# A two-direction selective scan on one core: TensorE instead of GpSimd finishes the softplus, B's halves lie in two row groups, and the steps stand in other units

## Chip, cores and metric

One core of one Trainium2 chip. The metric is the device time of one execution in microseconds; it was 964.92 us before the change (median of three runs, 964.48 to 966.71).

## What is computed

The input is x, 8 batches of 1024 positions and 128 channels. Per batch:

```python
xn = layernorm(x)
def scan(x):                       # once forward, once on the reversed sequence
    delta, B, C = split(x @ x_proj.T)          # 32, 16, 16 wide
    delta = softplus(delta @ dt_proj.T + dt_b)
    h[l] = exp(delta * A) * h[l-1] + delta * B * x     # 128 channels x 16 states
    return (h * C).sum(states) + D * x
out = x + (scan(xn) + scan(reversed xn)) * silu(net(xn))   # net: three layers of +1/-1 weights
```

## The kernel before

**Units.** A direction has 128 x 16 states, worked on as 16 tiles of 128 partitions (32 channels times 4 states) by 1024 positions. Such a tile is a *unit*. A batch has 32 units: 0 to 15 forward, 16 to 31 backward. Within a direction unit k belongs to set k // 4 (4 states) and block k % 4 (32 channels). Per unit s the engines do this:

- ScalarE makes the decay exp(delta * A), one PSUM bank per half of 512 positions (`decay_half`, L554). Half k of unit s may be written only when VectorE has scanned half k of unit s - 1.
- VectorE makes the input term u * B into the ring `h` of 8 (`input_term`, L807), except in five units of each direction, where GpSimd does it from `B_sb`, three units ahead (L488). Those are `GPSIMD_UNITS` (L48).
- VectorE scans the two halves (L829).
- GpSimd multiplies by C into `ch` (`times_C`, L501).
- TensorE copies B of a set onto all partitions of PSUM (`replicate_B`, L923, every fourth unit, once VectorE is done with the last set) and sums four units over the states into y (`sum_states`, L934).

VectorE's order within unit s is: input term of s, second half of s - 1, first half of s, then the steps written for s.

**Copies by DMA.** `d_rep` and `u_rep` hold delta and u with each channel on four partitions. A block of 32 channels takes four DMAs (`spread_block`, L308). SyncE issues every DMA of the kernel, in one hand-written order (L402 to L430): at each unit it may wait for what a copy reads or for its buffer, and whatever comes later stands behind. C and B of a set come out of DRAM (`bc_rows`) by `load_C` and `load_B` (L331). `B_sb` has one buffer, so B of a set is loaded only after GpSimd's last input term of the set before. B and C of a direction get to DRAM with `store_bc` (L326).

**The rest of a batch** is woven between the units by hand. The table `body` (L83) has 40 steps of TensorE into two PSUM banks, `work`, in turn: step p may start only when step p - 2 has been taken out (`bank_free`, L296). Each entry says in which units TensorE issues its matmuls (second field) and in which unit ScalarE, or VectorE for "log" and "u", takes the result (third field). A half such as 16.5 means between ScalarE's two decays. `U` is 32, so U + 3 is unit 3 of the following batch. `AT` (L100) places all else: statistics and normalisation of the next batch, `exp_of`, the SiLU, SyncE's loads and stores. The steps are "turn" (transposing xn), "delta", "BC", "net0" to "net2", "log", "u" (xn again for delta * x) and "store".

**Softplus** of a direction, as max(z, 0) + log(1 + exp(-|z|)), goes through five places:

1. "delta": ScalarE takes |z| into `ez` and max(z, 0) into `pos` (L572, L573). `pos` shares its memory with `u`, so ScalarE first waits until the u of the other direction has been copied (L570).
2. `exp_of` (L615): ScalarE turns `ez` into exp(-|z|), and writes 1 - e/2 into `small`. `small` shares its memory with `delta`, so ScalarE waits for the delta copies (L623).
3. `small_log1p` (L474): GpSimd makes e(1 - e/2).
4. "log": ScalarE writes log(1 + e) into a `work` bank, half by half (L630); VectorE takes the larger of the two values into `small` (`log1p`, L790).
5. `softplus` (L479): GpSimd adds `small` and `pos` into `delta`, and only then may SyncE copy delta and VectorE make u (L796).

```python
pool.tensor_tensor(delta[:], small[:], pos[:], ALU.add).then_inc(delta_ready, 1)          # L479
after(sp, bx_gpsimd_ready, by_gpsimd(pb, s) + 1)                                          # L356
rows = slice(2 * S * d, 2 * S * (d + 1))                                                  # L918
last = pe.matmul(B_rep[:, cols(half)], select[rows, t, :], bc[rows, cols(half)],          # L923
```

## Time and profile before

| | |
|---|---|
| median of three runs | 964.92 us |
| time of the profiled execution | 969.2 us |
| its span | 967.4 us |
| busy: VectorE, GpSimd | 91%, 90% |
| busy: TensorE, ScalarE | 84%, 63% |
| chain that ended last | TensorE 42%, VectorE 16%, issue 14%, ScalarE 12%, SyncE's queue 7%, GpSimd 4% |

Busy times are those of whole instructions. A wait is put down to the engine whose signal came last. Two instructions of VectorE overlap a little at their ends, so starts, not durations, add up.

### The profile page before, as it was taken

To read this page: it belongs to the slowest core of one execution; us is meant where nothing else is said; L and a number is where in the kernel's file an instruction comes from. 1 tells how busy PE (TensorE), PEld (TensorE's weight loads), DVE (VectorE), ACT (ScalarE), POOL (GpSimd) and SP (SyncE) were. 2 spreads that over 40 slices of the span, in tenths; PEclk is the share of its full clock that TensorE was granted. 3 is DMA by queue.
4 is the path that set the end of the run, shared out by engine and by line. 5 is a ranking of instruction groups with operands and counts; after the bars stand their busy time and mean duration, and the time that the engine had idled before them with its cause. 6 is when DMAs were issued, how large, how long until landed. Compare 5 with 4: busy or idle time off the path is not lost.

```text
span 967.4 us, 11247 instructions
## 1 busy us (share of the span) xinstructions
PE 815.7 (84%) x2550; PEld 300.5 (31%) x2550; DVE 879.3 (91%) x921; ACT 612.9 (63%) x977; POOL 866.1 (90%) x417
## 2 busy tenths in 40 slices
PE   6998977979779796997979887897977989789764
PEld 4332322423233232332324332233323323233221
DVE  5789899999999899998999989999899989999994
ACT  5557666576674757657665676656676576764552
POOL 3389998999989998999989999899898999989994
PEclk8798999999899798998979999898999979999887
DMA  2627446473755738455483654747355472755730
GB/s 51 197 77 206 143 137 189 136 212 97 193 161 145 201 96 232 138 138 166 138 245 102 172 166 139 205 135 194 115 167 164 141 228 71 199 161 134 200 94 22
DMA packets 70912, 147.59 MB, mean 153 GB/s; under 512 B 12648, under 2 KB 38120, under 8 KB 70896
## 3 DMA queue, kind: packets, MB, share of 16 engines
q1 hardware_dynamic: 70896, 147.42, 53.9%
q8 instruction: 5, 0.08, 0.0%
q14 instruction: 11, 0.09, 0.0%
HBM read 76.07 MB, written 6.29 MB: 85 GB/s over the span
## 4 chain that ended last, share of the span: by engine, by line
PE 42%; DVE 16%; issue 14%; ACT 12%; SPq 7%; POOL 4%; DMA 4%; DVEq 1%; ACTq 0%; POOLq 0%
PE work L964 16%; DVE h L829 11%; PE B_rep L923 7%; SPq L308 6%; PE y L934 6%; ACT decay L554 5%; PE work L971 3%; PE work L956 3%; DVE h L807 2%; ACT x_in L611 2%; POOL ch L501 2%; PE work L952 2%; DMA d_rep<-delta 2%; PE work L976 1%; PE work L981 1%
## 5 line engine op out<-in xcount | busy, mean ns | idle before, releaser
L829 DVE TENSOR_TENSOR_SCAN h<-decay,h 128x512 f32<-128x512 f32 x512 | 616.9, 1240 | 42.5 <-ACT decay L554 34.6
L501 POOL TENSOR_TENSOR ch<-h,C_rep 128x1024 f32<-128x1024 f32 x256 | 599.3, 2360 | 26.6 <-DVE h L829 24.8
L554 ACT ACTIVATE decay<-d_rep,neg_A 128x512 f32<-128x512 f32 x512 | 346.6, 687 | 178.4 <-DVE h L829 154.2
L964 PE MATMUL work<-h,w 128*128 128x512 f32 x512 | 249.4, 629 | 41.9 <-ACT bc L580 32.2
L488 POOL TENSOR_TENSOR h<-u_rep,B_sb 128x1024 f32<-128x1024 f32 x80 | 188.8, 2360 | 55.5 <-DMA u_rep<-u 32.0
L807 DVE TENSOR_TENSOR h<-u_rep,B_rep 128x1024 f32<-128x1024 f32 x176 | 211.7, 1203 | 9.1 <-PE B_rep L923 8.6
L964 PEld LDWEIGHTS work<-h,w 128*128 128x128 f32 x512 | 95.7, 197 | 189.7 <-issue 160.0
L934 PE MATMUL y<-ch,gather 128*32 128x512 f32 x1024 | 130.7, 630 | 14.8 <-POOL ch L501 14.8
L923 PE MATMUL B_rep<-bc,select 32*128 32x512 f32 x256 | 129.3, 625 | 3.1 <-ACT bc L580 3.1
L960 PE MATMUL work<-xnT,w 128*128 128x512 f32 x128 | 82.7, 755 | 32.5 <-ACT h L582 30.7
L584 ACT ACTIVATE h<-work,s_net 128x512 f32<-128x512 f32 x64 | 43.8, 684 | 70.7 <-PE work L964 70.4
L923 PEld LDWEIGHTS B_rep<-bc,select 32*128 32x128 f32 x256 | 43.1, 187 | 88.8 <-issue 82.1
L971 PE MATMUL work<-h,w 128*128 128x512 f32 x128 | 60.8, 608 | 2.6 <-ACT h L584 2.5
L934 PEld LDWEIGHTS y<-ch,gather 128*32 128x32 f32 x1024 | 27.8, 115 | 110.5 <-issue 88.4
L582 ACT ACTIVATE h<-work,sign 128x512 f32<-128x512 f32 x64 | 42.9, 673 | 23.9 <-PE work L960 23.9
L956 PE MATMUL work<-xnT,w_delta 128*128 128x512 f32 x64 | 43.3, 791 | 6.4 <-ACT xnT L562 5.1
L960 PEld LDWEIGHTS work<-xnT,w 128*128 128x128 f32 x128 | 25.1, 224 | 72.4 <-ACT h L582 37.3
L950 PE MATMUL work<-ident,x_in 128*128 128x128 f32 x64 | 17.2, 421 | 29.4 <-ACT x_in L611 28.4
L474 POOL TENSOR_TENSOR delta<-delta,ez 128x1024 f32<-128x1024 f32 x15 | 35.3, 2355 | 3.8 <-ACT delta L625 3.8
L958 PE MATMUL work<-xnT,w_bc 128*128 128x512 f32 x64 | 35.3, 633 | 0.5 <-ACT u L573 0.5
L479 POOL TENSOR_TENSOR delta<-delta,u 128x1024 f32<-128x1024 f32 x15 | 35.4, 2357 | 0.0
L952 PE MATMUL work<-xnT,ident 128*128 128x512 f32 x60 | 30.9, 618 | 4.7 <-ACT gate L587 4.7
(95 smaller groups left out, 486.7 us busy)
## 6 DMA issues: line engine op xcount, KB each, us to landing
C_rep<-bc_rows SPq DMA_DIRECT2D x64, 512.0 KB, 4.5
B_sb<-bc_rows SPq DMA_DIRECT2D x64, 512.0 KB, 4.9
d_rep<-delta SPq DMA_DIRECT2D x248, 128.0 KB, 3.1
u_rep<-u SPq DMA_DIRECT2D x248, 128.0 KB, 2.8
x_in<-in_x SPq DMA_DIRECT2D x8, 512.0 KB, 4.2
x_res<-in_x SPq DMA_DIRECT2D x8, 512.0 KB, 5.5
out<-x_res SPq DMA_DIRECT2D x16, 256.0 KB, 2.3
bc_rows<-bc SPq DMA_DIRECT2D x16, 128.0 KB, 2.0
```

The source lines that it names most:

```text
L308: eng.dma_start(rep[r:P:SL, slot, :], source[g * CH:(g + 1) * CH, :]).then_inc(loaded[slot], 16)
L488: pool.tensor_tensor(h[:, s % NH, :], u_rep[:, slot, :], B_sb[:], ALU.mult)\
L501: pool.tensor_tensor(ch[:, s % NCG, :], h[:, s % NH, :], C_rep[:, t % RING, :], ALU.mult)\
L554: act.activation(decay[:, k, :], d_rep[:, slot, steps(s, k)[1]], ACT.Exp, scale=neg_A[:, d, at:at + 1])\
L807: dve.tensor_tensor(h[:, s % NH, :], u_rep[:, slot, :], B_rep[:], ALU.mult).then_inc(bx_ready, 1)
L829: dve.tensor_tensor_scan(into, a, into, initial, ALU.mult, ALU.add).then_inc(scanned[k], 1)
L923: last = pe.matmul(B_rep[:, cols(half)], select[rows, t, :], bc[rows, cols(half)], start=True, stop=True)
L934: last = pe.matmul(y[g * CH:(g + 1) * CH, cols(half)], gather[:], ch[:, m % NCG, cols(half)], start=False, stop=(s == UNITS - 1), skip_gro ...
L956: last = pe.matmul(dst[:], w_delta[:, arg, :], xnT[:, cols(half)], start=True, stop=True)
L960: last = pe.matmul(dst[:], w0[:, arg * P:(arg + 1) * P], xnT[:, cols(half)], start=True, stop=True)
L964: last = pe.matmul(dst[:], w1[:, t, arg * P:(arg + 1) * P], h1[:, t, :], start=(t == 0), stop=(t == FM - 1))
L971: last = pe.matmul(dst[:], w2[:, t, :], h2[:, t, :], start=(t == 0), stop=(t == FM - 1))
```

## The change

1. Softplus: `small` and `pos` get memory of their own. In a "log" step ScalarE still writes log(1 + e) into the bank. TensorE then adds `pos` onto it with an identity matmul (new entry in its second field), and VectorE's `log1p` writes delta itself. GpSimd's `softplus` is gone. The waits for the copies move from ScalarE (L570, L623) to VectorE (`delta_copied`, `u_copied`).
2. `bc` holds the two halves of B and C on 32 partitions each, side by side. `replicate_B`'s two matmuls so read different row groups. `store_bc` is two DMAs.
3. `B_sb` has two buffers, so `load_B` waits for the set before the last.
4. GpSimd's input terms are 3, 7, 10, 11, 15 instead of 3, 7, 11, 14, 15, and `body` and `AT` place the steps elsewhere.

The diff, cut (`start`, which mirrors it for the first batch, and SyncE's `first_batch` are left out; there B's second set is loaded ahead of x):

```diff
-    GPSIMD_UNITS = (3, 7, 11, 14, 15)
+    GPSIMD_UNITS = (3, 7, 10, 11, 15)
...
-        (0, (9, 10, 11, 11), (9,), "net1", 2, 0), (0, (9, 10, 11, 11), (11,), "net1", 3, 0),
-        (0, (12,), (11,), "u", 1, 0), (0, (12,), (11,), "u", 1, 1), (0, (12,), (12,), "net0", 1, 1),
-        (0, (12, 13, 14, 15), (13,), "net2", 0, 0), (0, (15,), (13.5,), "net0", 0, 1),
-        (0, (15,), (14.5,), "net0", 2, 1), (1, (16,), (16,), "turn", 0, 0), (0, (16,), (16.5,), "net0", 3, 1),
-        (1, (16,), (16.5,), "turn", 0, 1), (1, (16,), (17,), "delta", 0, 0), (1, (16,), (17.5,), "delta", 0, 1),
-        (0, (16, 18, 20, 21), (20.5,), "net1", 0, 1), (0, (19, 20, 20, 21), (20.5,), "net1", 1, 1),
-        (1, (21,), (21,), "BC", 0, 0), (1, (), (21, 21), "log", 0, 0), (0, (21, 22, 23, 25), (24,), "net1", 2, 1),
-        (1, (22,), (22,), "BC", 0, 1), (1, (), (24, 24), "log", 0, 1), (0, (24, 25, 25, 25), (25,), "net1", 3, 1),
-        (1, (25,), (26,), "u", 0, 0), (0, (25, 26, 28, 30), (27,), "net2", 0, 1), (1, (31,), (28.5,), "net0", 0, 0),
-        (1, (30,), (27,), "u", 0, 1), (1, (31,), (30,), "net0", 1, 0), (1, (31,), (31,), "net0", 2, 0),
-        (1, (U,), (31.5,), "net0", 3, 0), (1, (U,), (U + 0.5,), "delta", 1, 0), (1, (U,), (U + 1,), "BC", 1, 0),
-        (1, (U + 3,), (U + 3,), "delta", 1, 1), (1, (U + 1, U + 1, U + 4, U + 6), (U + 4.5,), "net1", 0, 0),
-        (1, (U + 4,), (U + 5.5,), "BC", 1, 1), (0, (U + 6,), (U + 5.5,), "store", 0, 0),
-        (0, (U + 7,), (U + 6,), "store", 0, 1), (1, (), (U + 5.5, U + 6), "log", 1, 0),
-        (1, (), (U + 6, U + 7), "log", 1, 1), (1, (U + 8, U + 8, U + 8, U + 8), (U + 8,), "net1", 1, 0)]
+        (0, (9, 10, 10, 10), (10,), "net1", 2, 0), (0, (9, 10, 10, 10), (10.5,), "net1", 3, 0),
+        (0, (10,), (10,), "u", 1, 0), (0, (10,), (11,), "u", 1, 1), (0, (11, 12, 13, 14), (12,), "net2", 0, 0),
+        (0, (14,), (12.5,), "net0", 1, 1), (0, (14,), (13.5,), "net0", 0, 1), (0, (14,), (14.5,), "net0", 2, 1),
+        (1, (17,), (17,), "turn", 0, 0), (0, (17,), (17,), "net0", 3, 1), (1, (17,), (17.5,), "turn", 0, 1),
+        (1, (19,), (18.5,), "delta", 0, 0), (1, (19,), (19.5,), "delta", 0, 1),
+        (0, (20, 20, 20, 21), (20,), "net1", 0, 1), (1, (21,), (21,), "BC", 0, 0),
+        (0, (21, 21, 22, 22), (22,), "net1", 1, 1), (0, (21, 21, 22, 22), (23,), "net1", 2, 1),
+        (1, (24,), (23, 23), "log", 0, 0), (1, (24,), (23, 23), "log", 0, 1), (1, (24,), (24,), "BC", 0, 1),
+        (0, (24, 25, 26, 26), (25,), "net1", 3, 1), (1, (26,), (25,), "u", 0, 0),
+        (0, (26, 26, 27, 29), (28,), "net2", 0, 1), (1, (30,), (28,), "net0", 0, 0), (1, (30,), (28,), "u", 0, 1),
+        (1, (30,), (30,), "net0", 1, 0), (1, (30,), (30.5,), "net0", 2, 0), (1, (U,), (31.5,), "net0", 3, 0),
+        (1, (U + 1,), (31.5,), "delta", 1, 0), (1, (U + 1,), (U + 2,), "BC", 1, 0),
+        (1, (U + 2,), (U + 1,), "delta", 1, 1), (0, (U + 4,), (U + 5,), "store", 0, 0),
+        (1, (U + 2, U + 4, U + 5, U + 6), (U + 5,), "net1", 0, 0), (1, (U + 6,), (U + 5,), "BC", 1, 1),
+        (0, (U + 6,), (U + 6,), "store", 0, 1), (1, (U + 7,), (U + 6, U + 6), "log", 1, 0),
+        (1, (U + 7,), (U + 6, U + 7), "log", 1, 1), (1, (U + 8, U + 8, U + 8, U + 8), (U + 8,), "net1", 1, 0)]
...
-        statistics=9, aggregate=11, rough_rstd=12, inverse=12, normalise=(15.5, 16), exp_0=19, small_0=19,
-        store_bc_0=21, softplus_0=24, silu=28, gate_y=U + 3, exp_1=U + 4,
-        small_1=U + 3, skip_term=U + 5, softplus_1=U + 7, store_bc_1=U + 2, load_delta_0=(25, 27, U, U + 1),
-        load_delta_1=(9, 12, 17, 17), load_u_0=(26, 27, 27, 28), load_u_1=(12, 11, 12, 14), 
-        load_residual=21, load_x=26, store=U + 4, set_ahead=3, sum=4)
+        statistics=9, aggregate=10, rough_rstd=10.5, inverse=10, normalise=(13, 15), exp_0=21, small_0=21,
+        store_bc_0=25, silu=29, gate_y=U + 2, exp_1=U + 4,
+        small_1=U + 4, skip_term=U + 4, store_bc_1=U + 3, load_delta_0=(28, 25, 30, U),
+        load_delta_1=(12, 11, 14, 16), load_u_0=(28, 29, 28, 29), load_u_1=(13, 12, 13, 13), 
+        load_residual=16, load_x=24, store=U + 5, set_ahead=3, sum=3)
...
-        small, pos = delta, u
-        bc = sb("bc", [P, L])
+        small = sb("small", [D, L])
+        pos = sb("pos", [D, L])
+        bc = sb("bc", [P, BANK])
...
-        B_sb = sb("B_sb", [P, L])
+        B_sb = sb("B_sb", [P, RING, L])
...
+        log_ready = sem("log_ready")
...
-        B_sb_loaded = sem("B_sb_loaded")
+        B_sb_loaded = [sem(f"B_sb_loaded{n}") for n in range(RING)]
...
+        def bc_part(d, half):
+
+            n = HALVES * d + half
+            return slice(2 * S * n, 2 * S * (n + 1))
+
...
-                return {"delta": z_taken, "BC": bc_ready, "log": log1p_ready, "u": u_ready}[step], \
+                return {"delta": z_taken, "BC": bc_ready, "log": delta_ready, "u": u_ready}[step], \
...
+        def delta_copied(eng, b, d):
+
+            for g in range(BLOCKS):
+                after(eng, d_rep_loaded[slot_of(D_TWICE, 1 - d, g)],
+                      16 * SL * (times_loaded(D_TWICE, b, 0, g) if d else times_loaded(D_TWICE, b - 1, 1, g)))
+            after(eng, u_ready, HALVES * (2 * b + d))
+
+        def u_copied(eng, b, d):
+
+            for g in range(BLOCKS):
+                after(eng, u_rep_loaded[slot_of(U_TWICE, 1 - d, g)],
+                      16 * SL * (times_loaded(U_TWICE, b, 0, g) if d else times_loaded(U_TWICE, b - 1, 1, g)))
+
...
-                sp.dma_start(bc_rows[d], bc[2 * S * d:2 * S * (d + 1), :]).then_inc(bc_stored, 16)
+                for half in range(HALVES):
+                    sp.dma_start(bc_rows[d, :, cols(half)], bc[bc_part(d, half), :]).then_inc(bc_stored, 16)
...
-                    after(sp, delta_ready, 2 * b + d + 1)
+                    after(sp, delta_ready, HALVES * (2 * b + d + 1))
...
-                pb, s = (b, m - 1) if m else (b - 1, UNITS - 1)
+                pb, s = (b, m - BLOCKS - 1) if m > BLOCKS else (b - 1, UNITS + m - BLOCKS - 1)
...
-                spread_set(B_sb[:], d, t * SL, B_sb_loaded)
+                spread_set(B_sb[:, t % RING, :], d, t * SL, B_sb_loaded[t % RING])
...
-            def softplus(b, d):
-
-                after(pool, log1p_ready, HALVES * (2 * b + d + 1))
-                pool.tensor_tensor(delta[:], small[:], pos[:], ALU.add).then_inc(delta_ready, 1)
-
             def input_term(b, s):
...
-                after(pool, B_sb_loaded, 16 * (SETS * (2 * b + d) + t + 1))
+                after(pool, B_sb_loaded[t % RING], 16 * (SETS // RING * (2 * b + d) + t // RING + 1))
...
-                pool.tensor_tensor(h[:, s % NH, :], u_rep[:, slot, :], B_sb[:], ALU.mult)\
+                pool.tensor_tensor(h[:, s % NH, :], u_rep[:, slot, :], B_sb[:, t % RING, :], ALU.mult)\
...
-                    after(pool, bc_stored, 16 * (2 * b + d + 2))
+                    after(pool, bc_stored, 16 * HALVES * (2 * b + d + 2))
...
-                    if s == AT["softplus_0"] and following:
-                        softplus(i + 1, 0)
...
-                    if s == AT["softplus_1"] and following:
-                        softplus(i + 1, 1)
...
-                    after(act, delta_ready, phase)
+                    after(act, delta_ready, HALVES * phase)
...
-                    if half == 0:
-                        for g in range(BLOCKS):
-                            after(act, u_rep_loaded[slot_of(U_TWICE, 1 - arg, g)],
-                                  16 * SL * (times_loaded(U_TWICE, b, 0, g) if arg else times_loaded(U_TWICE, b - 1, 1, g)))
...
-                    after(act, bc_stored, 16 * (2 * b + arg - 1))
-                    rows = slice(2 * S * arg, 2 * S * (arg + 1))
-                    act.copy(bc[rows, cols(half)], src[rows, :]).then_inc(bc_ready, 1)
+                    after(act, bc_stored, 16 * HALVES * (2 * b + arg - 1))
+                    rows = bc_part(arg, half)
+                    act.copy(bc[rows, :], src[rows, :]).then_inc(bc_ready, 1)
...
-                after(act, u_ready, HALVES * phase)
-                for g in range(BLOCKS):
-                    after(act, d_rep_loaded[slot_of(D_TWICE, 1 - d, g)],
-                          16 * SL * (times_loaded(D_TWICE, b, 0, g) if d else times_loaded(D_TWICE, b - 1, 1, g)))
+                after(act, delta_ready, HALVES * phase)
...
-                act.activation(work[bank][:], ez[:, cols(half)], ACT.Ln, bias=1.0).then_inc(work_full[bank], 1)
+                act.activation(work[bank][:], ez[:, cols(half)], ACT.Ln, bias=1.0).then_inc(log_ready, 1)
...
-                dve.tensor_tensor(delta[:], small[:], pos[:], ALU.add).then_inc(delta_ready, 1)
-                dve.wait_ge(delta_ready, 1)
+                dve.tensor_tensor(delta[:], small[:], pos[:], ALU.add).then_inc(delta_ready, HALVES)
+                dve.wait_ge(delta_ready, HALVES)
...
-            def log1p(phase, half, bank, use):
-
-                after(dve, small_ready, phase + 1)
+            def log1p(b, d, half, bank, use):
+
+                after(dve, small_ready, 2 * b + d + 1)
...
-                dve.scalar_tensor_tensor(out=small[:, cols(half)], in0=work[bank][:], scalar=-LOG_SLACK,
-                                         in1=small[:, cols(half)], op0=ALU.add, op1=ALU.max).then_inc(log1p_ready, 1)
+                if half == 0:
+                    delta_copied(dve, b, d)
+                dve.scalar_tensor_tensor(out=delta[:, cols(half)], in0=work[bank][:], scalar=-LOG_SLACK,
+                                         in1=small[:, cols(half)], op0=ALU.add, op1=ALU.max).then_inc(delta_ready, 1)
             def delta_times_x(b, d, half, bank, use):
-                after(dve, delta_ready, 2 * b + d + 1)
+                after(dve, delta_ready, HALVES * (2 * b + d + 1))
...
+                if half == 0:
+                    u_copied(dve, b, d)
...
-                rows = slice(2 * S * d, 2 * S * (d + 1))
...
-                    last = pe.matmul(B_rep[:, cols(half)], select[rows, t, :], bc[rows, cols(half)],
-                                     start=True, stop=True)
+                    rows = bc_part(d, half)
+                    last = pe.matmul(B_rep[:, cols(half)], select[rows, t, :], bc[rows, :], start=True, stop=True)
...
+                elif step == "log":
+                    after(pe, log_ready, HALVES * (2 * b + arg - 1) + half + 1)
+                    last = pe.matmul(dst[:], ident[:], pos[:, cols(half)], start=False, stop=True,
+                                     skip_group_check=True)
```

## Rows read from the trace of the kernel before

**Rows 1.** Page, part 1: busy us, share of the span, instructions.
```profile
PE 815.7 (84%) x2550; PEld 300.5 (31%) x2550; DVE 879.3 (91%) x921; ACT 612.9 (63%) x977; POOL 866.1 (90%) x417
```

**Rows 2.** Groups by line and form: busy us, mean ns | idle before, releasers.
```profile
L829 DVE TENSOR_TENSOR_SCAN h<-decay,h 128x512 f32<-128x512 f32 x512 | 616.9, 1240 | 42.5 <-ACT decay L554 34.6
L501 POOL TENSOR_TENSOR ch<-h,C_rep 128x1024 f32<-128x1024 f32 x256 | 599.3, 2360 | 26.6 <-DVE h L829 24.8
...
L923 PE MATMUL B_rep<-bc,select 32*128 32x512 f32 x256 | 129.3, 625 | 3.1 <-ACT bc L580 3.1
...
L479 POOL TENSOR_TENSOR delta<-delta,u 128x1024 f32<-128x1024 f32 x15 | 35.4, 2357 | 0.0
...
L790 DVE SCALAR_TENSOR_TENSOR delta<-work,delta 128x512 f32<-128x512 f32 x30 | 19.9, 666 | 0.0
```

**Rows 3.** Stretches from one batch's first scan to the next's: us, then busy of each engine.
```profile
34.80:150.90 116.10, 101.31 (x289) 35.82 (x288) 107.31 (x111) 77.82 (x125) 104.92 (x50) 0.91 0.53 150
...
380.70:496.50 115.80, 98.78 (x314) 36.01 (x312) 108.48 (x113) 76.02 (x121) 108.14 (x52) 0.93 0.57 161
...
843.90:952.20 108.30, 85.67 (x278) 29.94 (x276) 101.15 (x91) 62.43 (x92) 101.63 (x45) 0.90 0.48 138
```

**Rows 4.** Waits of VectorE in 380.7 to 496.5: us, times, longest.
```profile
DVE h L829 <- ACT decay L554: 3.9, 6, 1.0
DVE h L807 <- PE B_rep L923: 1.4, 3, 0.6
DVE u L796 <- PE work L952: 0.9, 1, 0.9
```

**Rows 5.** Waits of GpSimd in the same stretch.
```profile
POOL h L488 <- DMA B_sb<-bc_rows: 3.8, 1, 3.8
POOL ch L501 <- DVE h L829: 2.7, 3, 1.4
```

**Rows 6.** VectorE in order of time, 438 to 455: start, us, [idle before].
```profile
442.20 1.28 DVE L829 TENSOR_TENSOR_SCAN h<-decay,h 128x512 f32<-128x512 f32 x1 [0.67 <-ACT decay L554]
...
448.52 3.73 DVE L829 TENSOR_TENSOR_SCAN h<-decay,h 128x512 f32<-128x512 f32 x3 [0.57 <-ACT decay L554]
...
452.82 1.22 DVE L807 TENSOR_TENSOR h<-u_rep,B_rep 128x1024 f32<-128x1024 f32 x1 [0.58 <-PE B_rep L923]
```

**Rows 7.** VectorE in order of time, 380 to 397.
```profile
384.98 1.22 DVE L829 TENSOR_TENSOR_SCAN h<-decay,h 128x512 f32<-128x512 f32 x1 [0.76 <-ACT decay L554]
...
389.54 3.73 DVE L829 TENSOR_TENSOR_SCAN h<-decay,h 128x512 f32<-128x512 f32 x3 [1.04 <-ACT decay L554]
...
394.97 1.22 DVE L807 TENSOR_TENSOR h<-u_rep,B_rep 128x1024 f32<-128x1024 f32 x1 [0.59 <-PE B_rep L923]
```

**Rows 8.** ScalarE in order of time, 380 to 386.
```profile
383.01 0.69 ACT L572 ACTIVATE ez<-work,bias_dt 128x512 f32<-128x512 f32 x1 [1.48 <-DMA u_rep<-u]
```

**Rows 9.** SyncE's DMA issues in order of time, 365 to 391.
```profile
366.55 2.42 SPq L308 DMA_DIRECT2D u_rep<-u  x4
...
372.35 8.21 SPq L308 DMA_DIRECT2D u_rep<-u  x12
380.68 0.55 SPq L331 DMA_DIRECT2D C_rep<-bc_rows  x1
...
382.00 5.66 SPq L308 DMA_DIRECT2D d_rep<-delta  x8
```

**Rows 10.** Waits of SyncE in 380.7 to 496.5.
```profile
SPq L308 <- POOL delta L479: 16.8, 2, 10.9
```

**Rows 11.** TensorE in order of time, 380 to 395.
```profile
385.59 3.78 PE L964 MATMUL work<-h,w 128*128 128x512 f32 x4 [4.43 <-ACT bc L580]
...
391.00 1.94 PE L934 MATMUL y<-ch,gather 128*32 128x512 f32 x16
392.87 1.98 PE L923 MATMUL B_rep<-bc,select 32*128 32x512 f32 x4
```

**Rows 12.** A stretch of TensorE alone: us, busy, granted clock, DMA share, GB/s.
```profile
384.20:391.10 6.90, 5.51 (x10) 0.51 0.89 295
```

More of the change, by code:

```diff
@@ L113, in build_scan_and_gate @@
         (1, (U + 4,), (U + 4,), "BC", 1, 0), (1, (U + 5, U + 5, U + 5, U + 5), (U + 5,), "net1", 0, 0),
-        (1, (U + 6,), (U + 6,), "BC", 1, 1), (1, (), (U + 7, U + 7), "log", 1, 0),
-        (1, (), (U + 7, U + 7), "log", 1, 1), (1, (U + 8, U + 8, U + 8, U + 8), (U + 8,), "net1", 1, 0)]
+        (1, (U + 6,), (U + 6,), "BC", 1, 1), (1, (U + 7,), (U + 7, U + 7), "log", 1, 0),
+        (1, (U + 7,), (U + 7, U + 7), "log", 1, 1), (1, (U + 8, U + 8, U + 8, U + 8), (U + 8,), "net1", 1, 0)]
     end = [step for step in body if step[0] == 0]
@@ L387, in first_batch @@
                 store_bc(0, 0)
-                after(sp, delta_ready, 1)
+                after(sp, delta_ready, HALVES)
                 spread_block(sp, d_rep, delta, slot_of(D_TWICE, 0, 2), 2, d_rep_loaded)
@@ L397, in first_batch @@
                 spread_set(C_rep[:, 1, :], 0, S + SL, C_rep_loaded[1])
+                spread_set(B_sb[:, 1, :], 0, SL, B_sb_loaded[1])
                 load_x(1)
[L399 to L400 removed]
             def units(i, now=True, following=True, more=True):
@@ L854, in units @@
                         if step == "log":
-                            log1p(2 * b + arg, half, bank, use)
+                            log1p(b, arg, half, bank, use)
                         if step == "u":
```

8 lines of the change are left out of this document (3 added, 5 removed).

## The prediction

> **What bounds it.** The page's busy shares, read first, name two engines at some 90%, VectorE and GpSimd, with TensorE at 84% behind them [rows 1]: no engine bounds the kernel alone. So I cut the trace at each batch's first scan. Seven batches take 114.1 to 116.1 us, 115.7 on average (34.8 to 843.9, over 7), the last 108.3 [rows 3]. In the batch from 380.7, GpSimd runs 32 products with C, 10 input terms, 2 first steps and 2 last steps of the softplus, 46 x 2.36 = 108.6 us [rows 2]. VectorE's own work is what is left of the batch once its waits are taken off. These are 3.9 + 1.4 + 0.9 = 6.2 us [rows 4], so 115.8 - 6.2 = 109.6 us. Two engines with 109.6 and 108.6 us of work share a period of 115.8.
>
> Who waits for whom decides. None of VectorE's waits ends on GpSimd [rows 4]; GpSimd waits 3.8 us for B_sb and 2.7 us for scans [rows 5]. So GpSimd is not the pacemaker: **VectorE with its 6.2 us of waits sets the time**, and 109.6 us is the floor as long as its work stays. The change takes no work from VectorE (22 input terms, 64 scans, 4 log1p, 4 u as before). It can win its waits, at most 6.2 x 7 + some 6 in the last batch = 49 us. I took them one by one.
>
> **The change, wait by wait.**
> (a) Four waits for decays between 442 and 449, the first 0.67 and the last 0.57 us, and 3.9 less the two of (c) and (d), 2.1, in all [rows 4, 6, 7]. ScalarE there does both normalise halves, two turns and two deltas between units 15.5 and 17.5, beside its decays. The new places are 13 and 15 (normalise), 17 and 17.5 (turn), 18.5 and 19.5 (delta). I take 1.8 of the 2.1 as won; the delta at 18.5 falls before unit 19, in which GpSimd makes the input term and VectorE leaves ScalarE one instruction less of time: 0.3 stays.
> (b) 0.58 us for B_rep at unit 20 [rows 6], and 0.2 more at another set (1.4 less this one and (e)'s) [rows 4]. TensorE now copies B before net1's block and does so faster, see (g): won.
> (c) 0.76 us at unit 1 [rows 7]. ScalarE stood 1.48 us in "delta" of direction 1 for the u copies [rows 8], because pos lay in u; the decay stood behind it. With memory of its own this wait goes. VectorE takes it over at its "u" step of unit 10, where the copies are long there: won.
> (d) 1.04 us at unit 2 [rows 7]: the block-2 delta copy came late. SyncE was issuing without a pause: 4 DMAs of u from 366.55, 12 more from 372.35, C at 380.68, the delta blocks from 382.00 [rows 9]. From u's readiness to C that was 14.1 us, with 4 delta DMAs and x between. In the new order delta's two first blocks are asked for before u, so only 16 u DMAs stand between: 16 x 0.68 = 10.9 us (8.21 / 12 from [rows 9]). But u's second half moves from unit 27 to 28, a unit of 109.6 / 32 = 3.4 us less the 0.9 us wait of (f), so the net is 3.2 - 2.5 = 0.7 us earlier. I keep 0.5 of the 1.04.
> (e) 0.59 us for B_rep at unit 4 [rows 7]: TensorE came late, after a pause of 4.43 us and 6.9 us at half clock [rows 11, 12]. That may come back: 0.3 kept.
> (f) 0.9 us in u [rows 4]: the net2 block before it is spread over units 26 to 29, and u asked for at 28: won.
> Of 6.2 us, 1.1 stay.
>
> (g) **New work on TensorE.** Four additions of pos, each two matmul records like half a copy of B (256 records for 64 copies of two halves); a record takes 625 ns and the next starts (1.98 - 0.62) / 3 = 0.45 us after it [rows 2, 11], so 0.9 us each, 3.6 us a batch. It is paid back by B's halves. Now the 4 records of a copy run one after another, 1.98 us, while 16 records on four column groups take 1.94 us, four at a time [rows 11]. If row groups act like column groups, a copy takes 1.1 us, and the batch's eight 8 x 0.9 = 7.2 us less; if not, nothing. I take 7.2, by the nearest row. Either end lies beside VectorE's work (98.8 us of TensorE's 115.8 [rows 3]), so both cost nothing in the sum; if TensorE is what is late, the worse end is 3.6 us more a batch and I count it under the rivals. The Trainium skill (TensorE: Matmul & The Clock Gate, Part 3: Packing small matmuls) agrees that matmuls on different row groups overlap, but adds that matmuls start strictly in program order; with two passes to a matmul the halves would then overlap in one of two slots only, and a copy would save 0.45 us, not 0.9. The 16 records of y starting four at a time speak against that reading. The sum is the same by both.
>
> (h) **The new wait.** VectorE's log1p now waits for TensorE, which waits for ScalarE. In direction 0 all sits in unit 23, whose input term is GpSimd's. After the scan that lets it, ScalarE does a decay, net1 and two logs, about 0.65 + 0.65 + 0.6 + 0.6 us (estimates from ScalarE's 0.69 us instruction of the same size [rows 8], of which some 0.05 overlaps), and TensorE's 0.9 + 0.2 follows. VectorE gets there after two scans, 2.5 us. The first sum is ready at 3.0, the second at 3.9: waits of 0.5 and, behind the first log1p, 0.3 to 0.4 us. Bounds: 0, if TensorE's part were free, as the log steps of before never waited (idle 0.0 at L790 [rows 2]), and 4.43, the longest pause of TensorE shown [rows 11]. I take 0.9, nearest to the first. Behind log1p stand unit 24's input term and the second scan of 23. In direction 1 (units 6 and 7) TensorE has done its store step; 0. On ScalarE, unit 6 (store, two logs, 1.6 us ahead of GpSimd's unit 7): 0.4.
>
> (i) **Off the path.** GpSimd loses 2 x 2.36 = 4.7 us, to 103.9; nobody waited for its product, so it counts for nothing by itself. Delta is ready a GpSimd queue earlier: SyncE stood 16.8 us in the batch for it [rows 10], covered by SyncE's slack; if that cover went it would show as (d). The second B buffer ends GpSimd's 3.8 us wait only in part, as SyncE's order, not the buffer, was late; VectorE never waited for that either. The second store_bc DMA is one more issue of SyncE, at most 0.68 us [rows 9], twice. In 10 and 11 GpSimd's terms come back to back as 14 and 15 did: 0. store_bc of direction 1 waits for unit 5's BC with C and B of set 2 behind it, needed by GpSimd in unit 7, as before in 8.
>
> **Sum.** 109.6 + 1.1 + 0.9 + 0.4 = 112.0, against 115.8: 3.8 us a batch, 26.6 in seven. Of the last batch's waits (108.3 us for work that lacks the next batch's) I take 1.4. So 28 us off the profiled execution's 969.2: 941. That one lies 4.3 above the median; I take the saving off the median: 964.9 - 28 = **937 us**.
>
> **Rivals.**
> - *Waits form again* (25%): the steps were moved all over, and half of the 6.2 us comes back somewhere, TensorE late by its 3.6 us among it. 109.6 + 3.1 + 0.9 = 113.6, 2.2 x 7 = 15: 950 us. For it: 98.8 us of TensorE in 115.8 leaves it little room.
> - *The seam at half clock* (9%, slower): TensorE pauses before skip_term, now for gate_y at unit 2. Behind it stand skip, store, three of net1 and BC, 14 records x 0.45 and 8 transposes of a quarter of the columns (0.45 / 4) = 7.2 us, and ScalarE waits for BC in unit 5 with the decays behind it. At full clock that leaves 1 to 2 us to spare; at half clock it is 7.2 late, 5.4 past a spare of 1.8. 109.6 + 2.4 + 5.4 = 117.4, so 1.6 x 7 = 11: 976 us. It decides from 3.8 us of lateness on. A pause of 4.43 us was followed by 6.9 us at clock 0.51, which is the lower of 1.2 and 2.4 GHz [rows 11, 12]. The same page of the Trainium skill (section HAM oscillation — how this bites in real kernels) says that waits between bursts of matmuls bring the half rate back; by that rule this rival is the likelier outcome, and this trace shows such a stretch at this very seam. I stay at 9%, as work there has slack and the stretches seen are short.
> - *Nothing moves* (5%): what GpSimd is spared was slack, and the waits merely change places: 965 us.
> - *All waits go* (6%): 965 - 49 = 917 us.
>
> **Numbers.** The forecast has 55%. 922 to 957 holds it and the first rival, 80%. A measurement tells 0.2%, 2 us, from no change: faster 0.55 + 0.25 + 0.06 = 0.86, same 0.05, slower 0.09.
>
> **What would show it.** Right: batches of 111 to 113 us; GpSimd at 104 us of work in them, still named by no wait of VectorE; no decay wait at units 16 to 18 and 1; a wait of log1p for TensorE under 1 us at unit 23; four B_rep records in about 1.1 us. Wrong: VectorE waiting for GpSimd's product, B_rep waits at unit 4 or 8 of over 1 us, a longer stretch at half clock behind gate_y, or SyncE issuing the block-2 copy of delta later than before relative to the scans.

## The result, and the profile after

The changed kernel takes **955.13 us** (median of four runs, 953.61 to 958.19), the one before 965.82 beside it (964.48 to 969.12): a ratio of 0.9888, 95% interval 0.9852 to 0.9924. That is 10.7 us faster, where 28 were forecast; the time lies within the stated 922 to 957, near its upper end. The profiled execution took 955.04 us, span 953.2. That of before took 969.2, which is 3.4 above its median here, so the profiles differ by 14.2 us and the medians by 10.7.

Page of the changed kernel, part 1:

```profile
PE 783.7 (82%) x2610; PEld 276.5 (29%) x2610; DVE 873.1 (92%) x921; ACT 610.2 (64%) x977; POOL 832.0 (87%) x402
```

Its stretches from one batch's first scan to the next's (columns as in [rows 3]): the first batch, one of the middle and the last:

```profile
34.80:150.50 115.70, 95.53 (x299) 32.52 (x298) 106.82 (x111) 78.72 (x127) 101.11 (x48) 0.96 0.52 152
...
491.70:604.70 113.00, 94.60 (x321) 32.88 (x320) 107.47 (x113) 75.66 (x121) 103.29 (x49) 0.95 0.57 165
...
830.60:938.20 107.60, 83.13 (x279) 27.82 (x278) 100.93 (x91) 61.28 (x90) 98.87 (x43) 0.86 0.45 138
```

Seven batches take 113.7 us on average, (830.6 - 34.8) / 7, against 115.6 before, (843.9 - 34.8) / 7 [rows 3]: 13.3 us in all, 0.7 more in the last batch and 0.2 behind it, the 14.2 of the profiles. Between the two middle batches GpSimd's work fell by 4.8 us, TensorE's by 4.2 although it does four additions more. Waits of VectorE in the batch from 491.7 (us, times, longest):

```profile
DVE delta L797 <- PE work L961: 2.2, 2, 1.6
DVE h L816 <- PE B_rep L932: 1.5, 1, 1.5
DVE h L838 <- ACT decay L566: 1.0, 1, 1.0
DVE h L838 <- DVE stats L724: 0.2, 1, 0.2
```

These are 4.9 us where the forecast had 2.4, and none of them stood in the batch of before in this place [rows 4]: the decay waits of units 16 to 18 and of unit 1, the u wait and the B_rep waits at units 4 and 20 are gone, and others have come. What is left of the batch without them, VectorE's own pace, is 113.0 - 4.9 = 108.1 us (109.6 before). VectorE in order of time, with the three largest of them in brackets:

```profile
534.18 1.22 DVE L816 TENSOR_TENSOR h<-u_rep,B_rep 128x1024 f32<-128x1024 f32 x1 [1.51 <-PE B_rep L932]
...
559.69 1.22 DVE L838 TENSOR_TENSOR_SCAN h<-decay,h 128x512 f32<-128x512 f32 x1 [1.00 <-ACT decay L566]
...
575.29 1.37 DVE L797 SCALAR_TENSOR_TENSOR delta<-work,small 128x512 f32<-128x512 f32 x2 [1.62 <-PE work L961]
```

The first is unit 12, the second unit 19, the last unit 23.

One batch is not the whole. In the six batches between the first and the seventh start of `gate`, an instruction that VectorE has once a batch (162.60 to 855.51 us before, 159.89 to 839.57 after), a batch falls from 115.5 to 113.3 us, the waits in it from 6.1 to 5.3, and the rest from 109.4 to 108.0. So the waits gave 0.8 us a batch, where 3.8 were forecast, and 1.4 came from VectorE's pace, from which the forecast expected nothing.

TensorE at units 11 to 12 and at unit 23:

```profile
528.95 1.12 PE L964 MATMUL work<-xnT,ident 128*128 128x512 f32 x2 [1.64 <-ACT h L592]
530.00 1.92 PE L942 MATMUL y<-ch,gather 128*32 128x512 f32 x16
531.86 1.12 PE L983 MATMUL work<-h,w 128*128 128x512 f32 x2
532.91 1.13 PE L932 MATMUL B_rep<-bc,select 32*128 32x512 f32 x4
...
570.96 1.92 PE L942 MATMUL y<-ch,gather 128*32 128x512 f32 x16
572.82 1.13 PE L932 MATMUL B_rep<-bc,select 32*128 32x512 f32 x4
573.87 1.98 PE L961 MATMUL work<-pos,ident 128*128 128x512 f32 x4
```

The waits at units 12 and 23 come from here. Ahead of unit 12, TensorE stood 1.64 us until ScalarE had taken net1 out of its bank (now at unit 10.5). Three things then stood in TensorE's order ahead of the B copy: the second half of u's transposes, the sum over states, and net2's first matmul. At unit 23 the additions come after the sum (1.92 us) and the B copy. And the copy itself is what was hoped for: 4 records in 1.13 us, against 1.98 [rows 11]. The groups say the same over the kernel:

```profile
L932 PE MATMUL B_rep<-bc,select 32*128 32x512 f32 x256 | 73.7, 651 | 19.2 <-DVE h L816 16.0 <-ACT bc L588 3.2
...
L961 PE MATMUL work<-pos,ident 128*128 128x512 f32 x60 | 31.2, 645 | 4.1 <-ACT work L635 4.1
...
L797 DVE SCALAR_TENSOR_TENSOR delta<-work,small 128x512 f32<-128x512 f32 x30 | 20.5, 685 | 17.0 <-PE work L961 16.0 <-issue 1.0
```

A record takes no less than before (651 ns, 625 before), but 256 of them now cover 73.7 us instead of 129.3 [rows 2]. The 30 log1p, which never waited before, wait 16.0 us for the additions. GpSimd's waits in the same batch show what became of its 4.8 us:

```profile
POOL ch L517 <- DVE h L838: 6.8, 6, 2.2
POOL h L504 <- DMA B_sb<-bc_rows: 2.3, 1, 2.3
```

It waits 6.8 us for scans, against 2.7, and 2.3 for B_sb, against 3.8 [rows 5].

### The profile page after: what moved, and what is told of

It reads as the page before. It is cut to its first block, busy times and chain, and to the rows that moved or that the text cites. A ratio compares the mean times of both kernels' runs of the same rounds, so it can differ in the third digit from the quotient of the medians.

```text
span 953.2 us, 11393 instructions
## 1 busy us (share of the span) xinstructions
PE 783.7 (82%) x2610; PEld 276.5 (29%) x2610; DVE 873.1 (92%) x921; ACT 610.2 (64%) x977; POOL 832.0 (87%) x402
## 4 chain that ended last, share of the span: by engine, by line
PE 24%; issue 21%; DVE 20%; POOL 15%; ACT 9%; SPq 6%; DMA 3%; DVEq 1%; POOLq 1%; ACTq 0%
DVE h L838 16%; POOL ch L517 11%; PE work L976 8%; SPq L316 6%; PE y L942 6%; ACT decay L566 4%; DMA B_sb<-bc_rows 3%; PE B_rep L932 3%; POOL h L504 2%; PE work L968 2%; DVE h L816 1%; PE work L961 1%; DVE stats L724 1%; PE work L970 1%; DVEq L24 1%
## 5 line engine op out<-in xcount | busy, mean ns | idle before, releaser
L976 PE MATMUL work<-h,w 128*128 128x512 f32 x512 | 238.5, 614 | 21.5 <-ACT pos L581 21.5
L816 DVE TENSOR_TENSOR h<-u_rep,B_rep 128x1024 f32<-128x1024 f32 x176 | 210.6, 1197 | 14.3 <-PE B_rep L932 14.2
L942 PE MATMUL y<-ch,gather 128*32 128x512 f32 x1024 | 147.7, 702 | 20.1 <-POOL ch L517 20.1
L976 PEld LDWEIGHTS work<-h,w 128*128 128x128 f32 x512 | 94.1, 192 | 153.1 <-issue 131.7
L932 PE MATMUL B_rep<-bc,select 32*128 32x512 f32 x256 | 73.7, 651 | 19.2 <-DVE h L816 16.0
L972 PE MATMUL work<-xnT,w 128*128 128x512 f32 x128 | 69.6, 639 | 13.4 <-ACT h L590 6.9
L983 PE MATMUL work<-h,w 128*128 128x512 f32 x128 | 67.2, 638 | 5.1 <-ACT h L592 5.1
L932 PEld LDWEIGHTS B_rep<-bc,select 32*128 32x128 f32 x256 | 19.7, 188 | 75.2 <-issue 45.5
L968 PE MATMUL work<-xnT,w_delta 128*128 128x512 f32 x64 | 35.8, 664 | 3.6 <-ACT h L590 3.4
L972 PEld LDWEIGHTS work<-xnT,w 128*128 128x128 f32 x128 | 21.4, 192 | 52.3 <-ACT h L590 24.9
L797 DVE SCALAR_TENSOR_TENSOR delta<-work,small 128x512 f32<-128x512 f32 x30 | 20.5, 685 | 17.0 <-PE work L961 16.0
L983 PEld LDWEIGHTS work<-h,w 128*128 128x128 f32 x128 | 21.5, 193 | 49.3 <-issue 37.8
```

What stands on the lines that cost most here:

```text
L816: dve.tensor_tensor(h[:, s % NH, :], u_rep[:, slot, :], B_rep[:], ALU.mult).then_inc(bx_ready, 1)
L942: last = pe.matmul(y[g * CH:(g + 1) * CH, cols(half)], gather[:], ch[:, m % NCG, cols(half)], start=False, stop=(s == UNITS - 1), skip_gro ...
L968: last = pe.matmul(dst[:], w_delta[:, arg, :], xnT[:, cols(half)], start=True, stop=True)
L972: last = pe.matmul(dst[:], w0[:, arg * P:(arg + 1) * P], xnT[:, cols(half)], start=True, stop=True)
L976: last = pe.matmul(dst[:], w1[:, t, arg * P:(arg + 1) * P], h1[:, t, :], start=(t == 0), stop=(t == FM - 1))
L983: last = pe.matmul(dst[:], w2[:, t, :], h2[:, t, :], start=(t == 0), stop=(t == FM - 1))
```

## The experiments

My theory after this reading: the gain that is missing went into two new waits of VectorE for TensorE (units 12 and 23), GpSimd's relief is worth nothing, and the row groups' worth is small, as TensorE lies beside VectorE. The rival: TensorE's time is itself what VectorE's waits follow, so the row groups carry the gain and the rest of the change costs. Each kernel was timed in alternation with the kernel before, which gave 966.3 to 967.8 us. The changed kernel itself, again:

> The changed kernel itself, as the mark for the three beside it. Both theories: 953 to 956 us, with the waits of VectorE in a steady batch as in its profile (4.9 us: 1.6 + 0.6 in log1p, 1.5 for B_rep at unit 12, 1.0 for a decay at unit 19).

Measured 955.86 us, ratio 0.9883 [0.9845, 0.9921]. It is what the next runs stand against. In the edits below, of a line of `body` only the entries that change are shown.

**The additions ahead of the B copy.** In `body` of the changed kernel:

```diff
-        (1, (24,), (23, 23), "log", 0, 0), (1, (24,), (23, 23), "log", 0, 1),
+        (1, (23,), (23, 23), "log", 0, 0), (1, (23,), (23, 23), "log", 0, 1),
```

> TensorE's additions of direction 0 stand in its unit 23 instead of 24, so ahead of the copy of B. Theory (log1p's wait at unit 23 is TensorE's order: the additions stand behind the copy): log1p waits 0.4 to 0.6 us instead of 1.6, at most 0.4 of it comes back as a wait for B_rep at unit 24; 0.7 us a batch, 5 us in all, 950. Rival (VectorE, ScalarE and TensorE hang in one loop, so a wait that is taken away comes up at the next joint): log1p waits less but the time stays within 2 us of the changed kernel.

950.95 us, 0.9836 [0.9797, 0.9874]. The batch from 490.5 has

```profile
DVE h L816 <- PE B_rep L932: 1.8, 2, 1.5
DVE delta L797 <- PE work L961: 1.4, 2, 0.8
```

The wait at unit 23 halved (longest 0.8), and B's at unit 12 stayed. The four runs took 950.18 to 952.67 us, those of the changed kernel beside them 953.94 to 956.50. So the order of TensorE's steps is a cause of the wait at unit 23.

**net2 behind the B copy**, for unit 12:

```diff
-        (0, (11, 12, 13, 14), (12,), "net2", 0, 0)
+        (0, (12, 12, 13, 14), (12,), "net2", 0, 0)
```

> The first matmul of net2, half 0, stands in unit 12 behind the copy of B instead of in unit 11 ahead of it. Theory (the 1.5 us at unit 12 is TensorE being late by what stands ahead of the copy): the wait falls by the 0.9 to 1.1 us of that matmul to 0.4 to 0.6; 7 us in all, 948. Rival (the wait comes up again at the next joint): within 2 us of the changed kernel.

949.88 us, 0.9819 [0.978, 0.9857]. Batch from 489.4:

```profile
DVE delta L797 <- PE work L961: 2.2, 2, 1.6
DVE h L838 <- ACT decay L566: 1.7, 2, 1.0
DVE h L816 <- PE B_rep L932: 0.4, 1, 0.4
```

1.1 us of B's wait went and 0.7 of decay waits came. Over the kernel 6.0 us are won (949.02 to 950.50 in four runs), more than the waits of this one batch account for; between the first and the seventh `gate` a batch takes 112.6 us, against 113.3.

**One row group**, the halves one after another, in the changed kernel (ScalarE's copy into `bc` and the two stores are fitted to it, not shown):

```diff
-        bc = sb("bc", [P, BANK])
+        bc = sb("bc", [P, L])
...
-                    rows = bc_part(d, half)
-                    last = pe.matmul(B_rep[:, cols(half)], select[rows, t, :], bc[rows, :], start=True, stop=True)
+                    rows = slice(2 * S * d, 2 * S * (d + 1))
+                    last = pe.matmul(B_rep[:, cols(half)], select[rows, t, :], bc[rows, cols(half)], start=True,
+                                     stop=True)
```

> Only the row groups undone: both halves of B and C on the same 32 partitions, the copy's matmuls one after another; two store DMAs stay. Theory (TensorE is late at units 12 and 23 with the copy ahead of log or input term): each of these waits grows by the 0.9 us, 1.5 to 2 us a batch, 11 to 15 us in all, 966 to 970, so the row groups carry as much as the whole measured gain. Rival (of the prediction: the copy lies beside VectorE's work): within 2 us of the changed kernel.

**986.77 us**, 1.0204 [1.0165, 1.0244]: 31 us more than the changed kernel, and slower than before. In the batch from 393.0:

```profile
393.00:509.20 116.20, 103.38 (x321) 36.80 (x320) 107.51 (x111) 75.59 (x122) 103.47 (x50) 0.93 0.55 160
```

```profile
DVE delta L797 <- PE work L962: 3.6, 2, 3.0
DVE h L816 <- PE B_rep L932: 2.3, 1, 2.3
DVE h L838 <- ACT decay L566: 1.7, 2, 1.0
```

TensorE has 8.8 us more of work in a batch, and VectorE waits 5.9 us for it instead of 3.7. This fell outside both theories' numbers and turned me to the rival.

**The row groups alone**, on the kernel before (the `bc` layout, the two stores and `rows = bc_part(d, half)` of the change, nothing else):

> The kernel before with B's halves in two row groups and nothing else. Theory (row groups only shorten what TensorE is late with; before, VectorE waited 1.4 us a batch for B_rep and 0.9 for u, and nothing else hung on the copy): at most 2.3 us a batch goes, 1 to 1.5 likely, 7 to 11 us in all, 955 to 959. Rival (the row groups are the whole gain, the other parts nothing): 10 to 12 us, as much as the full change, with GpSimd's softplus still there.

**946.01 us**, 0.9778 [0.975, 0.9806]. One part alone gives 21 us, twice the whole change and more than either side of this run's forecast allowed. VectorE's only wait in the batch from 374.3, and the copy:

```profile
DVE h L835 <- ACT decay L560: 3.8, 7, 1.0
```

```profile
385.24 1.13 PE L929 MATMUL B_rep<-bc,select 32*128 32x512 f32 x4
```

The waits for B_rep and for u [rows 4] went without a step being moved: they were TensorE's lateness. Over six batches 5.6 us of waits for u became none, and 7.6 us for B_rep became 2.6. And in the chain of work that ended last TensorE has 13% of the span here, where it had 42% before.

**The copy made twice**: the same kernel, its faster copy repeated so that it takes the old time again:

```diff
-                for half in range(HALVES):
+                for half in (*range(HALVES), *range(HALVES)):
```

> b1_before_row_groups (946) with the two matmuls of each copy of B made twice, so that a copy takes TensorE 2 us as in the kernel before, in the new layout. Theory (the 21 us are TensorE's time ahead of the steps that stand behind the copy): all comes back, 964 to 969. Rival (something else in the layout, such as BC's shorter rows or the two store DMAs, gives part): 950 to 960.

971.34 us, 1.0047 [1.0025, 1.007], 5 us above the kernel before it and 2 above what was expected.

```profile
466.62 1.99 PE L929 MATMUL B_rep<-bc,select 32*128 32x512 f32 x8
```

```profile
DVE h L835 <- ACT decay L560: 4.5, 7, 1.3
DVE h L813 <- PE B_rep L929: 1.0, 2, 0.8
DVE u L802 <- PE work L957: 0.9, 1, 0.9
```

With 1.99 us a copy all of the gain is gone, and the waits for B_rep and u are back. So the gain is TensorE's time; the new layout and the second store, which this kernel keeps, show no gain of their own.

**GpSimd busy again**: 960 columns of idle product at unit 24 and at unit 7 of the next batch, in the changed kernel:

```diff
+        idle = sb("idle", [P, 960])
...
+            def extra():
+                pool.tensor_tensor(idle[:], idle[:], idle[:], ALU.mult)
...
+                    if s in (24, UNITS + 7) and following:
+                        extra()
```

> The changed kernel with a multiplication of 128x960 by GpSimd on a tile of its own in the two places of the old softplus, 2.2 us each. Theory (GpSimd has slack and paces nothing): within 2 us of the changed kernel, its idle time down by 4.4 us a batch. Rival (what GpSimd was spared is the gain): 4.4 us a batch back, 31 us, 986.

956.35 us, 0.9897 [0.9868, 0.9925], as the changed kernel. GpSimd does 106.7 instead of 103.3 us of work in the batch from 492.4 and its waits for scans shrink by as much:

```profile
POOL ch L522 <- DVE h L845: 3.5, 3, 2.2
```

So 3.4 of the 4.8 us that GpSimd was spared were handed back at no cost: they are slack.

**The new parts in the old units**: all of the change but `body`, `AT` and GPSIMD_UNITS; TensorE adds at units 21 and 25, and at 6 and 7, and direction 0's second log1p stands at 25 instead of 24.

> All of the change but the new units: body, AT and GPSIMD_UNITS as before, the additions put where they fit (units 21, 25, 38, 39), the second log1p of direction 0 one unit later. Theory (the crowd on ScalarE at units 15.5 to 18 is placement, the u wait and the copies are the parts): the decay waits of 2.1 us at 16 to 18 stay, those at unit 1 and for B_rep go, log1p waits 1 to 2 us: 955 to 965. Rival (the parts carry the gain, the units nothing): 950 to 956.

**1014.43 us**, 1.0502 [1.0472, 1.0532]: 49 us above the highest time expected. The two longest of VectorE's waits in the batch from 397.6, which takes 120.8 us:

```profile
DVE h L837 <- ACT decay L565: 6.9, 8, 2.3
DVE u L804 <- PE work L963: 3.2, 1, 3.2
```

The additions need steps made for them. Which of the old steps they collide with was not taken apart.

**Built up from the row groups.** To price the other parts I added them one by one: memory of their own for `small` and `pos`, softplus still GpSimd's; then two B buffers; then all the new units, still with GpSimd's softplus. The edits are the change's own lines, except that GpSimd's `softplus` now waits for the delta copies; in the third the "log" steps lose TensorE's part:

```diff
-        (1, (24,), (23, 23), "log", 0, 0), (1, (24,), (23, 23), "log", 0, 1),
+        (1, (), (23, 23), "log", 0, 0), (1, (), (23, 23), "log", 0, 1),
...
+                    if s == 23 and following:
+                        softplus(i + 1, 0)
```

> The kernel before with the row groups (946) and, besides, small and pos in memory of their own, the waits for the copies moved to GpSimd's last softplus step and VectorE's u step; softplus still ends on GpSimd, units as before. Theory (these waits held ScalarE at unit 1 and 2, where VectorE still loses 0.5 us a batch): 2 to 4 us less, 942 to 944. Rival (the copies are late for the decays anyway): within 1 us of 946.

> The kernel of b3_own_memory with two buffers for B_sb. Theory (no wait of VectorE ends on GpSimd or on B_sb, SyncE only gets past load_B earlier): within 1.5 us of b3_own_memory. Rival (SyncE is late with the delta copies because it stands at load_B): 3 us less or more.

> The changed kernel with the softplus ended by GpSimd again (in its units 23 and 39), all else as changed: row groups, own memory, two buffers, new units. Theory now (the additions on TensorE make VectorE wait for TensorE, 1.6 + 0.6 us a batch, and push u and net2 back, 1.5 more): 2.2 to 3 us a batch less than the changed kernel, 15 to 21 us, 935 to 940. Rival (the new units carry the loss, not the additions): 950 to 955. A second rival: GpSimd's step comes too late for u at unit 25, 1 to 4 us a batch more: 955 to 980.

944.1 [0.9727, 0.9797], 944.68 [0.9726, 0.9788] and 950.22 us [0.9792, 0.985]. Own memory is worth 1.9 us, which is within the intervals, the second buffer nothing, and the new units cost 5.5 us in place of a gain. The three largest of VectorE's waits in two batches of the third, from 489.4 to 714.7:

```profile
DVE h L824 <- POOL ch L523: 3.0, 2, 1.5
DVE h L846 <- ACT decay L576: 2.4, 3, 1.8
DVE h L846 <- POOL h L510: 1.2, 2, 0.6
```

Here VectorE waits for GpSimd, 4.2 us in two batches; in the changed kernel it does not. These units may suit a GpSimd that is spared the softplus, but no run tests that. And still this kernel is faster than the changed one, by 955.86 - 950.22 = 5.6 us: that is what the additions on TensorE cost, less what sparing GpSimd the softplus gives. The 15 to 21 us expected of it did not come; the time is that of the first rival.

**Four moves at once.** On the changed kernel: the two moves above, ScalarE takes direction 0's first delta at 19 instead of 18.5 (for the decay wait at unit 19), and direction 1's additions stand one unit earlier.

```diff
-        (1, (19,), (18.5,), "delta", 0, 0)
+        (1, (19,), (19,), "delta", 0, 0)
...
-        (1, (U + 7,), (U + 6, U + 6), "log", 1, 0), (1, (U + 7,), (U + 6, U + 7), "log", 1, 1)
+        (1, (U + 6,), (U + 6, U + 6), "log", 1, 0), (1, (U + 6,), (U + 6, U + 7), "log", 1, 1)
```

> The changed kernel with four steps moved: the two moves of e1 and e2, the first delta of direction 0 taken at unit 19 instead of 18.5, the additions of direction 1 in TensorE's unit 6 instead of 7. Theory (four waits with four causes, each TensorE's or ScalarE's order): 0.7 + 0.9 + 0.9 + 0.5 = 3.0 us a batch, 21 us in all, 935. Rival (the loop has other joints close behind): 943 or more.

948.63 us, 0.9799 [0.9766, 0.9831]; 935 was expected of four moves, and two of them had given 5 and 6 alone. Waits in the batch from 378.0:

```profile
DVE delta L797 <- PE work L961: 1.1, 1, 1.1
DVE h L816 <- PE B_rep L932: 1.1, 3, 0.4
DVE h L838 <- ACT decay L566: 0.8, 3, 0.3
DVE h L838 <- DVE stats L724: 0.2, 1, 0.2
```

Of 4.9 us of waits 3.2 are still there, in more and smaller pieces. And what is left of the batch without them is 490.1 - 378.0 - 3.2 = 108.9 us, where the changed kernel had 108.1: 0.8 of the 1.7 us won was given back in VectorE's own pace. Four moves are not told from one of them by these times (948.63 against 949.88 and 950.95). Then this kernel with a sixth input term for GpSimd in each direction, `GPSIMD_UNITS = (3, 7, 10, 11, 14, 15)`, so that its slack is used:

> e6_four_moves with a sixth input term per direction on GpSimd (unit 14), so that the time the change frees there is used. Theory (GpSimd was only spared slack; handed VectorE's work it turns into time): VectorE's work falls by 2 x 1.1 us a batch, GpSimd's rises by 2 x 2.36 to 108.6 us as before the change; 2.2 x 8 = 18 us less, 931. Rival (units without VectorE's input term leave ScalarE too little time, or GpSimd becomes what VectorE waits for): 942 or more, with new waits for decays at units 13 to 15 or for GpSimd.

946.38 us, 0.9791 [0.9765, 0.9817], where 931 would have been the whole of VectorE's relief. The two largest waits in the batch from 374.5:

```profile
DVE h L838 <- ACT decay L566: 2.5, 4, 1.2
DVE delta L797 <- PE work L961: 1.1, 1, 1.1
```

The relief came and was spent again: without its 5.4 us of waits in all this batch is 486.8 - 374.5 - 5.4 = 106.9 us, 2.0 less than 108.9, but the waits rose from 3.2. The decays, 0.8 in all before, now take 2.5, of which 0.83 stands at unit 14 and 1.21 at unit 30, the two that changed hands: with an input term less, VectorE reaches the next scan before ScalarE has its decay. And on the own-memory kernel, whose steps are those of before, direction 0's deltas later, for the decay waits there:

```diff
-        (1, (16,), (17,), "delta", 0, 0), (1, (16,), (17.5,), "delta", 0, 1),
+        (1, (16,), (17.5,), "delta", 0, 0), (1, (16,), (18.5,), "delta", 0, 1),
```

> b3_own_memory (944.1) with the two deltas of direction 0 taken at units 17.5 and 18.5 instead of 17 and 17.5. Theory (the waits of 0.7, 0.7 to 1.7 and 0.6 us at 16 to 18 are a crowd on ScalarE, worked off one step later): 1 us a batch less, 7 us, 937. Rival (the crowd is normalise and turn, not delta): within 2 us of 944.

956.4 us, 0.9899 [0.9867, 0.9931]: 12 us worse than the 944.1 it was made from. In the batch from 377.7 the decay waits are 2.2 us, against 3.1 in the own-memory kernel's batch from 373.4, but its one B_rep wait of 0.5 us has become 2.2:

```profile
DVE h L823 <- PE B_rep L939: 2.2, 1, 2.2
```

Last, the new units with GpSimd's softplus, net2's move and direction 0's first delta at 19:

> The kernel of b5_gpsimd_softplus_new_units with net2 behind the copy of B (as e2) and the first delta taken at unit 19. Theory: another 1.1 + 0.9 us a batch less, 10 to 14 us below b5_gpsimd_softplus_new_units. Rival (as e6_four_moves showed, moves don't add up): less than half of that.

**943.0 us**, 0.9746 [0.9704, 0.9789], the best median; its interval and the own-memory kernel's, 0.9727 to 0.9797, overlap, so the two can't be told apart. It is 7.2 us below the kernel without the two moves, where 10 to 14 were expected. All three of the best have the row groups and leave the softplus to GpSimd.

## Why the forecast was wrong in size

**The step that failed is (g)**, "either end lies beside VectorE's work [...], so both cost nothing in the sum". The size was right: a copy saves 0.85 us, where 0.9 was said. Its worth was not: TensorE's time is the largest term of what was measured. Saving it on the copies alone gained 21 us, taking it back cost 25 (946.0 to 971.3; 26 by ratios) or, in the changed kernel, 31. A share of 98.8 in 115.8 us said that TensorE had 17 us to spare over a batch; it did not say that it had any where VectorE's next instruction reads what TensorE makes, as at units 4, 20 and 27 [rows 4, 6, 7]. The profile of before had two signs of it. VectorE waited for B_rep and work, and I gave those waits, in (b), (e) and (f), to the moved steps; the row groups alone end most of them, without a move. And TensorE had 42% of the chain that ended last, VectorE 16%, which the forecast left aside.

The ledger from before to after, from the runs above. The first column is a difference of medians. The runs came from two chips, so the second takes the differences of the ratios, times 966.96 us:

| part | by medians, us | by ratios, us |
|---|---|---|
| row groups (966.96 to 946.01) | -20.95 | -21.5 |
| memory for `small` and `pos` (to 944.10) | -1.91 | -1.5 |
| two B buffers (to 944.68) | +0.58 | -0.5 |
| new units (to 950.22) | +5.54 | +6.2 |
| additions on TensorE, softplus off GpSimd (to 955.86) | +5.64 | +6.0 |
| sum | -11.10 | -11.3 |

The first is far clear of its interval, the second and third are within theirs, and the last two lie at the edge of theirs one by one and clear of them together. Of the new units' 5.5 us some 3.2 lie in the first batch, whose steps stand in `start`: from its first scan to the next batch's it takes 113.4 us with own memory and 116.6 with the new units. What makes it longer was not taken apart.

In the middle of the kernel the parts look like this, one profiled execution each, from the first `gate` to the seventh, in us a batch:

| kernel | batch | VectorE's waits | the rest |
|---|---|---|---|
| before | 115.5 | 6.1 | 109.4 |
| row groups alone | 112.7 | 3.7 | 109.0 |
| and own memory | 112.4 | 3.5 | 108.9 |
| and two B buffers, new units | 112.7 | 4.7 | 108.0 |
| the changed kernel | 113.3 | 5.3 | 108.0 |
| the changed kernel, one row group | 116.4 | 8.3 | 108.1 |

The row groups take waits away, the new units and the additions bring waits back, and VectorE's own pace gets faster mostly with the new units. The forecast had the moves and the memory as the winners, at 3.8 us a batch, and the row groups at none. So the time came out above the forecast because the moved steps, put at a gain, cost 5.5 us, and the additions another 5.6; with one row group the rest of the change makes the kernel 20 us slower than before (986.77 against 966.92). Only the row groups, put at nothing, turned this into a gain, and that they brought the time into the stated range is luck. The prices hold in this order of steps alone: in the old units the same additions cost 1014.43 - 944.68 = 70 us.

The 17.3 us between 28 and 10.7, by the profiles: 11.8 because the seven batches take 113.7 us and not 112.0, 0.7 in the last batch, 1.5 because I took 115.8 for all seven batches of before (their average is 115.6, not the 115.7 that I read), and 3.5 because the profiles differ by more than the medians, less 0.2 behind the last batch. (A slip without weight: the last rival's 965 - 49 is 916, not 917.)

The other steps:
- **(a)** right in kind: the waits of units 16 to 18 went. What stays is 1.0 us at unit 19, not 0.3. With the delta at 19, one of four moves, the longest decay wait is 0.3; alone it was not tested.
- **(b), (f)** gone as said in this batch, but the row groups alone end them there too. What I had not seen is the wait of 1.5 us at unit 12, where u's copy, the sum and net2 stand ahead of B's. Missed altogether.
- **(c)** right: no wait at unit 1. **(d)** and **(e)**: 0.5 and 0.3 were kept, and neither stands in this batch.
- **(h)** mis-sized: 2.2 us instead of 0.9, 1.6 of it at unit 23 and 0.6 at unit 6, where none was expected. I counted 0.9 + 0.2 us for TensorE behind ScalarE's logs and left out what stood in TensorE's order, the sum (1.92 us) and the B copy (1.13). Moving the additions ahead of the copy won 5 us, as this account asks.
- **(i)** right as far as tested: 3.4 us of GpSimd's relief handed back cost nothing, the second buffer gives nothing, and no wait of VectorE names GpSimd in these batches of the changed kernel.
- The pace of VectorE's own work fell from 109.6 to 108.1 us, a gain of 1.5 a batch that no step had. The traces say where it lies. The 64 scans, each from its start to the next start with waits taken off, cover 76.6 us in the batch from 380.7 of before and 75.1 in the one from 491.7 of the changed kernel. Scans in a long unbroken row are dearer: the six from 486.58 before take 7.54 us until the next instruction starts, 1.26 each, and the other row of six there 1.22 each; the two from 529.70 after take 2.30, 1.15 each. Before has two rows of six in that batch, the changed kernel none above four. No run changes this alone.
- Of the rivals, "waits form again" (950 us) is what came, in kind: 2.4 us forecast against 4.9 measured. The forecast's saving also came off a profile 3.4 us above its median.
- *The seam at half clock* did not come. A stretch at the lower clock is there, but it ends ahead of the work that the rival put behind gate_y (all engines, columns as in [rows 3]; then TensorE in order of time):

```profile
492.10:494.90 2.80, 0.00 (x0) 0.00 (x0) 2.80 (x3) 2.39 (x4) 2.16 (x1) 1.00 0.92 296
494.90:498.30 3.40, 3.31 (x10) 0.90 (x14) 3.40 (x4) 1.19 (x2) 1.72 (x1) 0.50 0.99 318
498.30:511.00 12.70, 11.54 (x52) 5.37 (x48) 12.70 (x12) 9.74 (x15) 12.70 (x7) 1.00 0.31 97
```

```profile
494.99 2.07 PE L976 MATMUL work<-h,w 128*128 128x512 f32 x2 [2.91 <-ACT pos L581]
...
501.00 1.98 PE L950 MATMUL y<-xnT,skip_diag 128*128 128x512 f32 x4 [0.41 <-DVE gate L843]
```

TensorE stood 2.91 us for ScalarE, the granted clock then was 0.50, the lower level, for 3.4 us of work, and it was full again from 498.3. The pause for gate_y is 0.41 us, and all behind it ran at full clock. VectorE shows no wait for the stretch. The Trainium skill (TensorE: Matmul & The Clock Gate, HAM oscillation — how this bites in real kernels) says that waits between bursts of matmuls bring the half rate back. The trace agrees, with a pause of 2.91 us ahead of 3.4 us at 0.50; the time that the rival made of it did not come.

## What to carry to other kernels

An engine with some 15% of its time free can still set the pace, if what it makes is read at fixed places: before you cost its work at nothing, list the places at which the bounding engine waits for it, and what stands ahead of that work in its order; its share of the chain that ended last is a first sign. Price each part of a change by itself, since here one part gave twice the whole and the others took half back. Do not add up the gains from removing waits: of 4.9 us a batch, four moves meant to win 3.0 left 3.2.
